# Q and k rows stacked by SBUF-to-SBUF copies of 16 rows instead of through memory, with casts, warm-up matmuls and one table load moved

## The diff under test

The spill of `split` to memory and the reads back are replaced by copies from `split` straight into `qk_st`: one request for each head and slot, 16 source rows that stand eight partitions apart into 16 adjacent rows, 2 KB per row for q and for k each. That is 48 requests of 64 KB per batch where 4 writes and 16 reads stood. ScalarE's cast of the high part of q and k now waits for the copies of the batch before. The casts and rests of the weights of v, the output and the block come later in the first step; the two casts and rests of the turned blocks are pulled apart on ScalarE and VectorE; the first layer norm stands ahead of the first weight's rest; warm-up matmuls are 14 and 6 at the start instead of 16 and 9, and 15 instead of 6 ahead of the second half of the last norm; ScalarE loads the table of Gelu at the start of the tail, and takes the second half of the scores ahead of the first Gelu.

```diff
-STACKED = 16 * 2 * len(RUNS)
+STACKED = 16 * 4 * SLOTS
...
-        WARM_START, WARM_FIRST = 16, 9
-        WARM_TURN, WARM_NORM = 4, 6
+        WARM_START, WARM_FIRST = 14, 6
+        WARM_TURN, WARM_NORM = 4, 15
...
             def stack(value, half):
 
-                sp.wait_ge(spilled[half], value["spilled", half])
+                sp.wait_ge(taken["qk"], value["split", half])
+                in_order = split[:, 2 * half:2 * half + 2, :, :].rearrange("p i t n -> p (i t) n")
                 for g in (2 * half, 2 * half + 1):
...
-                    pairs = slice(2 * g, 2 * g + 2)
-                    for tile in range(2):
-
-                        first_head = tile * HALF // 2 + 2 * (g % 2)
-                        slot = 0
-                        for run in RUNS:
-
-                            first, apart = 2 * PARTS * half, 2 * PARTS - run
-                            src = part_rows[first * D:(first + 2 * apart) * D].rearrange("(i r) h n -> r i h n", i=2)
-                            row = tile * TILE + slot * D
-                            sp.dma_start(qk_st[row:row + run * D, :, pairs, :].bitcast(F32)
-                                         .rearrange("r i h n -> r i (h n)"),
-                                         src[0:run * D, :, first_head:first_head + 2, :]
-                                         .rearrange("r i h n -> r i (h n)")).then_inc(stacked[g], 16)
-                            slot += run
+                    for n in range(2):
+                        for slot in range(SLOTS):
+
+                            first, apart = (slot, PARTS) if slot < PARTS else (0, 2 * PARTS - 1)
+                            for tile in range(2):
+                                head = tile * HALF // 2 + 2 * (g % 2) + n
+                                row = tile * TILE + slot * D
+                                sp.dma_start(qk_st[row:row + D, :, 2 * g + n, :].bitcast(F32),
+                                             in_order[head::HALF, first:first + apart + 1:apart, :].bitcast(F32)
+                                             ).then_inc(stacked[g], 16)
...
                 act.wait_ge(ready["qk"], nth(b, 4, i))
                 if not (isinstance(b, int) and b == 0):
-                    act.wait_ge(spilled[i // 2], b * 32 + 32)
+                    for g in (i // 2 * 2, i // 2 * 2 + 1):
+                        if not (isinstance(b, int) and b == 1 and g == 0):
+                            act.wait_ge(stacked[g], stacked_by(g, b - 1))
...
             def tail():
+
+                nc.scalar.activation(unused[:, :], minus_half[:, :], ACT.Gelu_apprx_tanh)
                 half_hi_attention(3)
                 half_hi(0)
                 half_scores(0)
                 half_hi(1)
+                half_scores(1)
                 half_gelu_of(0)
-                half_scores(1)
                 half_gelu_of(1)
+
+            def high_weights(i):
+                act.wait_ge(weight_in[i], 16)
+                nc.scalar.copy(WEIGHTS[i][0][:, 0, :, :], raw[i]).then_inc(weight_hi, 1)
...
                 if r == 2 and on[1] and not (isinstance(b, int) and b + 1 < TURNED):
-                    hi_blocks(b + 1, 0)
                     hi_blocks(b + 1, 1)
...
                         hi_part(kind, b + off, i, xn_t)
+                        if isinstance(b, int) and b == -1 and i == 1:
+                            for n in range(2, len(WEIGHTS)):
+                                high_weights(n)
...
+                        if r == 2 and on[1] and not (isinstance(b, int) and b + 1 < TURNED):
+                            hi_blocks(b + 1, 0)
                         sigmoid(b, 4 * r + 2)
                         sigmoid(b, 4 * r + 3)
...
-            for i, (w, _) in enumerate(WEIGHTS):
-                act.wait_ge(weight_in[i], 16)
-                nc.scalar.copy(w[:, 0, :, :], raw[i]).then_inc(weight_hi, 1)
+            high_weights(0)
+            high_weights(1)
...
+                if turning:
+                    lo_blocks(b + 1, 0)
                 if on[-1]:
                     stats_2(b - 1, 1)
                 if turning:
-                    lo_blocks(b + 1, 0)
                     lo_blocks(b + 1, 1)
...
                 if first:
+                    low_weights(2)
                     low_weights(3)
...
             stats_1(0)
+            norm_1(0)
             low_weights(0)
-            norm_1(0)
             low_weights(1)
-            low_weights(2)
             lo_part("nt", 0, 0, xn_t)
```

More of the change, by code:

```diff
@@ L143, in layer @@
 def layer(nc, x, wq_t, wk_t, wv_t, wo_t, w_router, w_block, out):
-    parts = nc.dram_tensor("qk_parts", (4 * PARTS + 2, P, S), F32, kind="Internal").ap()
     xn_d = nc.dram_tensor("xn_blocks", (P, TC, H), F32, kind="Internal").ap()
@@ L225, in layer @@
         blocks_turned = sem("blocks_turned")
-        spilled = [sem(f"spilled{i}") for i in range(2)]
         stacked = [sem(f"stacked{g}") for g in range(GROUPS)]
@@ L424, in values @@
                     first = isinstance(m, int) and m == 0
-                    value["split", 2 * half] = nth(m, 4, 2 * half)
-                    value["split", 2 * half + 1] = nth(m, 4, 2 * half + 1)
-                    value["spilled", half] = m * 32 + 64
+                    value["split", half] = nth(m, 4, 2 * half + 1)
                     for g in (2 * half, 2 * half + 1):
-                        none = first or g == 0 and isinstance(m, int) and m == 1
-                        value["read", g] = None if none else stacked_by(g, m - 1)
                         value["scored", g] = None if first else (m - 1) * UNITS + (g + 1) * UNITS // GROUPS
@@ L453, in step @@
                         blocks_from_memory(value)
-                    spill(value, 2)
-                    spill(value, 3)
                     stack(value, 1)
@@ L460, in step @@
                 if on[1] and not first_batch:
-                    spill(value, 0)
-                    spill(value, 1)
                     stack(value, 0)
@@ L466, in step @@
                     load_x(1)
-                    spill_first(0)
-                    spill_first(1)
                     stack(value, 0)
-                    spill_first(2)
-                    spill_first(3)
                     stack(value, 1)
```

## The program it belongs to

```python
def attn(x, Wq, Wk, Wv, Wo):                      # x: 8 x 512 x 256
    q, k, v = (einsum('bsh,oh->bso', x, W) split into 16 heads of 16 for W in (Wq, Wk, Wv))
    w = sigmoid(einsum('bhqd,bhkd->bhqk', q, k) * 16 ** -0.5)
    w = w / (w.sum(axis=-1, keepdims=True) + 1e-6)
    return einsum('bsh,oh->bso', concat_heads(w @ v), Wo)

def ffn(x, w_router, w_block):
    top = top_k(x @ w_router, 3/4 of the 512 rows of a sequence)
    return x with the rows in top set to gelu(row @ w_block)      # tanh form

x = x + attn(layernorm(x), Wq, Wk, Wv, Wo)
x = x + ffn(layernorm(x), w_router, w_block)
```

## Where the time went without the edit

| what | value |
|---|---|
| time, median of three | 390.61 us |
| profiled execution, its own time / its span | 389.27 us / 387.5 us |
| TensorE (PE) busy | 366.7 us, 95% of the span |
| TensorE busy from 100 to 150 us | 49.73 us |
| ScalarE (ACT) busy | 314.4 us, 81% |
| VectorE (DVE) busy | 288.2 us, 74% |
| chain that ended last, by engine | PE 79%, DVE 6%, DMA 4%, ACT 4% |
| SyncE's DMA to the stacked rows | 124 issues, at most 0.44 us each from 140 to 184 us |
| granted clock, 0 to 370 / 370 to 380 / 380 to 388 us | 1.00 / 0.83 / 0.70 of full |

### One profiled run, no edit

The page is one execution under the profiler, slowest core; times in us unless marked ns, Lnnn a source line. Parts: engine busy times, 40 slices in busy tenths (PEclk is TensorE's granted clock), DMA queues, the critical chain, the costliest instruction groups (busy, mean ns, idle before and its releaser), DMA issues.

```text
span 387.5 us, 7994 instructions
## 1 busy us (share of the span) xinstructions
PE 366.7 (95%) x2718; PEld 210.7 (54%) x2718; DVE 288.2 (74%) x888; ACT 314.4 (81%) x389; POOL 93.2 (24%) x87
## 2 busy tenths in 40 slices
PE   6999999979999999999999999999999999998863
PEld 6864444526544565546554465545554456666563
DVE  5973436478967898588958898588958894587986
ACT  4477988878989898889989898889988896888822
POOL 4010011110821054111811063111811071110235
PEclk9999999999999999999999999999999999999996
DMA  6478478594968788697958787794958486910002
GB/s 203 161 193 158 115 159 169 167 182 167 180 186 204 169 176 203 187 149 195 195 190 184 170 160 193 211 215 121 210 192 164 136 161 220 148 18 3 2 27 81
DMA packets 44056, 61.27 MB, mean 158 GB/s; under 512 B 15936, under 2 KB 29120, under 8 KB 44032
## 3 DMA queue, kind: packets, MB, share of 16 engines
q1 hardware_dynamic: 44032, 60.96, 66.9%
HBM read 36.83 MB, written 24.12 MB: 157 GB/s over the span
## 4 chain that ended last, share of the span: by engine, by line
PE 79%; DVE 6%; DMA 4%; ACT 4%; issue 3%; POOL 1%; SPq 1%; DVEq 0%; POOLq 0%; ACTq 0%
PE ps_m L510 29%; PE ps_o L601 22%; PE ps_s L578 16%; ACT pr L807 3%; PE ps_o L650 3%; PE ps_s L628 2%; PE ps_o L504 2%; PE ps_m L495 2%; DMA qk_st<-qk_parts 2%; PE ps_s L510 1%; DMA qk_parts<-split 1%; DVE xn_t L998 1%; DMA xn_blocks<-xn 1%; DVE x L1115 1%; PE ps_m L555 1%
## 5 line engine op out<-in xcount | busy, mean ns | idle before, releaser
L807 ACT ACTIVATE pr<-ps_s 128x1024 f32<-128x1024 f32 x256 | 248.9, 1029 | 33.3 <-PE ps_s L578 28.4
L601 PE MATMUL ps_o<-pr,v_x 128*32 128x512 f32 x896 | 107.7, 598 | 0.3 <-DVE v_in L1101 0.2
L578 PE MATMUL ps_s<-qk_st 48*128 48x512 f32 x448 | 85.7, 452 | 2.4 <-DMA qk_st<-qk_parts 1.2
L578 PEld LDWEIGHTS ps_s<-qk_st 48*128 48x128 f32 x448 | 36.9, 184 | 66.2 <-ACT pr L807 52.4
L1461 POOL TENSOR_TENSOR att_t<-att,att_t 128x512 fp32r<-128x512 f32 x14 | 18.0, 1286 | 147.0 <-ACT att_t L800 147.0
L601 PEld LDWEIGHTS ps_o<-pr,v_x 128*32 128x32 f32 x896 | 23.4, 109 | 50.6 <-issue 49.5
L1456 POOL TENSOR_TENSOR rstd<-ve,minus_half 128x4 f32<-128x4 f32 x15 | 17.7, 1178 | 108.3 <-DVE ve L944 108.3
L1033 DVE TENSOR_TENSOR split<-ps_m,split 128x512 fp32r<-128x512 f32 x32 | 22.0, 689 | 17.9 <-ACT split L793 17.9
L1075 DVE STREAM_TRANSPOSE o_x<-ps_o 128x512 f32<-128x512 f32 x28 | 20.0, 716 | 15.0 <-PE ps_o L601 15.0
L793 ACT CAST split<-ps_m 128x512 fp32r<-128x512 f32 x32 | 19.1, 595 | 12.1 <-PE ps_m L510 12.1
L510 PE MATMUL ps_m<-xn_t,wq 128*128 128x512 f32 x96 | 26.4, 410 | 2.2 <-DVE xn_t L998 2.2
(11 more groups left out here) (127 smaller groups left out, 487.7 us busy)
## 6 DMA issues: line engine op xcount, KB each, us to landing
qk_st<-qk_parts SPq DMA_DIRECT2D x62, 256.0 KB, 5.7
qk_parts<-split SPq DMA_DIRECT2D x28, 512.0 KB, 3.8
qk_st<-qk_parts SPq DMA_DIRECT2D x62, 128.0 KB, 6.7
out<-y_out SPq DMA_DIRECT2D x16, 256.0 KB, 3.8
x_in<-in_L_attn_x SPq DMA_DIRECT2D x7, 512.0 KB, 9.2
x<-in_L_attn_x SPq DMA_DIRECT2D x7, 512.0 KB, 4.9
xn_blocks<-xn SPq DMA_DIRECT2D x6, 512.0 KB, 2.6
xn_b<-xn_blocks SPq DMA_DIRECT2D x24, 128.0 KB, 3.4
```

Source lines behind the costliest of these rows:

```text
L578: mm = nc.tensor.matmul(ps_s[:, n % 2, tile * S:(tile + 1) * S], k_st[rows, pair, kc * P:(kc + 1) * P], q_st[rows, pair, :], start=True, s ...
L601: mm = nc.tensor.matmul(ps_o[j * VW:(j + 1) * VW, :], v_x[:, kc, GROUP * g + j, :], pr[:, p, kk, j, :], start=kc == 0, stop=kc == TC - 1)
L807: nc.scalar.activation(pr[:, r % 2, kk, 2 * pair:2 * pair + 2, :].rearrange("p j q -> p (j q)"), ps_s[:, n % 2, :], ACT.Sigmoid, scale=SCA ...
```

## Expected

TensorE was taken to bound the kernel; gains of 2.0 (middle), 1.2 (start) and 0.5 us (tail) make 3.7, less 0.3 us for gains swallowed by later waits: 390.6 - 3.4 = 387.2 us, between 383.8 and 390.4 us.

## Timing with the edit

The kernel now needs 3.2% more time.

The changed kernel took 402.15 us (median, 400.15 to 403.70) and the kernel before 389.44 us (median of the runs beside it). The ratio is 1.032, with a 95% interval of 1.025 to 1.040: the change made the kernel slower by 3.2%, where 387.2 us was forecast.

A forecast was written before the change was run, and what follows sets the result against it.

The forecast's parts named there:

- Twelve requests of a group are issued in about 5 us: Direct copies: 12 requests replace one write and four reads, at no more than 0.44 us each, out in about 5 us.
- The copies matter only for when the stacked rows arrive, and everywhere else in the middle nothing changes: Middle: with direct copies a group's rows are there at about 83 instead of 84.4 us; elsewhere no gain.
- The forecast's way to the slow side: Middle: 48 requests a batch land slower, stacked rows about 1.5 us late in seven batches, about 399 us; slower by over 1% 0.11.
- Traffic taken away from memory in the middle of the kernel was hidden and brings nothing: Middle: q and k's trip through memory is hidden behind TensorE nearly everywhere, so removing it brings nothing beyond the waits.
- Two waits in the middle, for the blocks and for the stacked rows, go and bring 2.0 us: Second batch: TensorE's 1.2 us wait for stacked rows and most of its 1.2 us wait for blocks go, 2.0 us.
- The start brings 1.2 us: Start: two warm-up matmuls of 16 and three of 9 go, 1.4 us in the chain, of which 1.2 us counted.
- The tail brings 0.5 us: Tail: nine more warm-ups may give back 0.9 us on twelve matmuls at lowered clock; 0.5 us counted as VectorE is nearly full.
- TensorE bounds the kernel: Whole kernel: TensorE is the bound, busy for 95% of the span and 49.73 of 50 us between 100 and 150 us.
- the forecast's sum: Whole kernel: gains of 2.0 us in the middle, 1.2 us at the start and 0.5 us in the tail, 3.7 us.

## Looking back

### Why the prediction was wrong

**The main cause.** SyncE's queue came to hold up every step, by the number of its requests. A copy from SBUF to SBUF takes 0.59 us to issue, 0.63 us with the gap, and 48 of them in a batch take 30.4 us of a step of about 45 us, where the route through memory had four writes and 16 reads, with 3.6 us for eight reads. All other DMAs go through the same queue, which was issuing for 35.3 of 44.8 us in one step. The load of `x`, the stores of the output and the write of the blocks of the next normalised input are pressed together at the end of the step; the blocks come 2.8 us later behind their norm (11.5 instead of 8.7 us from its last piece to VectorE's turn of the blocks; 1.0 us of it is the write that leaves later, 1.3 us the write that lands slower, 0.5 us the reads), VectorE waits for them 35.3 instead of 18.2 us in all, and through ScalarE's casts and sigmoids TensorE stands still. A step, from the first read of the blocks to the same read in the next step, takes 45.5 instead of 43.2 us in the mean, and over the five such steps that is 11.4 us of the 12.9 us between the profiled spans. Two runs show the cause from both sides. With the same 3 MB per batch in 16 requests instead of 48 (of other heads, so that it does not compute the attention) the kernel took 383.35 us against 388.04 us before (ratio 0.989), and SyncE's queue was 0% of its chain. With q and k through memory and all else as in the changed kernel, 24 more requests of 2 KB in each batch that nobody needs raised 383.76 us to 400.04 us (ratios 0.989 and 1.033), and the queue was 22% of the chain, as in the changed kernel (21%).

**Point by point.**

- *Twelve requests of a group are issued in about 5 us.* Too small. It took the time to issue a read from memory (0.44 us at most, between 140 and 184 us) as the bound for a copy within SBUF. Measured was 0.59 us and 0.63 us with the gap, so 7.6 us for a group. Up to 64 KB it is a cost of the request and not of its bytes: 0.589 us for 2 KB and for 32 KB and 0.592 us for 64 KB (medians); for 128 and 256 KB it was 0.73 us. The Trainium skill, DMA: Bandwidth & Descriptors, section "Issuing engines are not separate DMA queues", calls the sequencer's time to initiate a DMA usually small relative to the DMA itself. By itself that roughly holds here, with 0.59 us beside 2.5 us until a copy lands; but landings overlap and issues do not, and the sum of the issues is what counted.
- *The copies matter only for when the stacked rows arrive, and everywhere else in the middle nothing changes.* This is the step that failed: what 48 requests take from SyncE's queue in each batch was put at nothing for the other DMAs. It was 30.4 us a batch, and it cost 2.3 us in each step. The forecast asked whether the rows come in time, which they mostly did, since TensorE waited for them once, 1.3 us, in the last batch. It did not ask what else SyncE issues. The forecast's way to the slow side had the rows late by 1.5 us in seven batches, at 399 us: the size was near, the mechanism another. Late landing does not explain it, as copies land in 2.5 us, and with the q row alone in each of the 48 requests, so half the bytes, the kernel still took 398.59 us.
- *Traffic taken away from memory in the middle of the kernel was hidden and brings nothing.* Right. Direct copies in few requests (ratio 0.989, 0.987 to 0.990) and the route through memory, both with the moved casts, warm-ups and table load (0.989, 0.988 to 0.991), cannot be told apart.
- *Two waits in the middle, for the blocks and for the stacked rows, go and bring 2.0 us.* The sum behind it did not give this: 71.61 us, 12 requests at 0.44 us and a landing of 6.96 us make 83.6 to 83.9 us, which is 0.5 to 0.8 us less than 84.4 us and not the whole wait of 1.2 us. The waits did go, but by what else was moved and without the direct copies: with q and k still through memory and the rest of the change in place, TensorE's waits for the rests of the blocks fell from 2.2 to 0.5 us and that for the rows was gone. All that was moved brought 4.3 us together (383.76 against 388.04 us), above the 3.7 us of the forecast's sum, but with other terms.
- *The start brings 1.2 us.* It brought 0.2 us with q and k through memory, and nothing in the changed kernel. With 28 warm-up instructions instead of 32 the transposes still came into the chain at about the same time (9.53 instead of 9.49 us), and cast and rest of the first input then stood in the chain, as feared; the first long products ended at 20.67 instead of 20.84 us, and at 20.83 us in the changed kernel.
- *The tail brings 0.5 us.* From the last transpose of the attention's output to the last row of y it is 16.53 us with q and k through memory and 16.55 us in the changed kernel instead of 16.79 us, so 0.2 to 0.3 us were won. The twelve products that were slow at the lowered clock did get their time back (1.68 instead of 2.90 us in the timeline). But after more warm-ups the chain there is VectorE from the norm to the end, with no matmul left in it.
- *TensorE bounds the kernel.* True before (79% of the chain), no longer after (42%, and SyncE's queue 21%). Its clock was lower at times, too: from 124 to 133 us, with a wait of 2.0 us up to 125.3 us, the granted clock was 0.60 to 0.65 of full, and 16 matmuls of a weighted sum took 3.57 us, where they take 1.85 us otherwise. The step with this stretch was the longest, 48.0 us beside 44.2 to 45.6 us.

**What stays open.** Why the write of the blocks lands slower, the largest part of the blocks' delay, was not tested by itself. In five steps of the changed kernel it left at most 1 us behind a load and two stores and took 3.8 to 4.5 us; where they had left about 3 us ahead of it, it took 2.6 us, and 2.9 us with 12 copies right behind it. That they share the DMA engines then is inferred; no run moved the stores alone, and it is not the whole story, as the first write of the kernel before took 4.2 us with no store near it. How many requests can be added before a step gets longer is open too: with the 24 empty requests SyncE issued for 31.0 us of a step, beside 35.3 us with the 48 copies, and the loss was much the same. How the 11.4 us divide between waiting and lowered clock was not separated. A repair by another order was tried once and failed: with 12 requests put between the write and the reads of the blocks the kernel took 421.47 us, since the reads then left 8.05 instead of 3.97 us behind the write.

### What to carry to other kernels

Before a few large DMAs are replaced by many small ones, add up the issuing time of every DMA in that engine's queue over one period, with the issue time of a request of the same kind (from SBUF to SBUF here 0.63 us with the gap), and set it against the period and its waits: the queue can be taken for four fifths of a step while the DMA engines are a third busy. Then look at what stands behind the new requests in program order, as that is what comes late, not the data of the requests. And judge the moves of a change apart from its main part: here they won 1.1%, which the loss by the copies buried.

### What the runs showed of the hardware that was not expected

- A DMA issued by SyncE from SBUF to SBUF occupied its queue for 0.59 us (median), whether it moved 2, 32 or 64 KB, and whether the source rows stood eight partitions apart (32 and 64 KB) or side by side (2 KB). From memory to the same rows it was 0.42 us (median) and 0.32 us at least, and from SBUF to memory 0.38 us for 512 KB.
- The 512 KB write of the blocks landed after 3.8 to 4.5 us where it left at most 1 us behind a load of 512 KB and two stores of 256 KB, and after 2.6 us where these had left about 3 us ahead.
